# A bitonic network on VectorE in place of the counting sort and scatter of the edges by source, in a four-layer graph network on one core

## The chip, the cores and the metric

The kernel runs on one core of a Trainium2 chip. The metric is the device time of one execution in microseconds (us): the median of three runs. One further execution was taken with the hardware profiler; its trace gives all rows below.

## What is computed

`x` has 50000 nodes of 256 features, and there are 50000 edges `src -> dst` with a weight each. Four residual layers follow one another, each with a LayerNorm. In short:

```python
agg = segment_sum(x[dst], src)                     # layer 1, sums by source
x = layernorm(x + ((agg + x) @ W1 + b1) @ W2 + b2)
...                                                # layer 2: two convolutions, sums by dst
...                                                # layer 3: two weighted hops, sums by src, with edge_weight
...                                                # layer 4: attention between the ends of edge i and node i
```

For the sums by source the edges must stand in order of `src`, each with its `dst` and its weight. For layer 2 they stand in order of `dst` already, which the kernel finds out at run time. Per node the kernel also needs the place where the node's edges end in that order (`src_end`).

## The kernel before

Nodes and edges lie in 128 partitions of T = 392 columns (50176 places, the last 176 padded). A tile is one column of 128, a group is G = 8 tiles, and there are 49 groups; buffers turn over R = 4 groups.

`gnn_stack` (L1892) calls stage after stage. Each stage is one block in which the five engines run their own instruction streams and wait on semaphores; a block ends with a barrier, and the next one begins behind it. What matters here is the front, in this order:

1. `constants` (L182): index ramps, identity and triangular matrices, zeros.
2. `EdgeSort.split` (L332): SP loads `src` (twice, once shifted by one), `dst` and the weights in twelve transfers, and VectorE splits each source into a quotient (`hi`) and a remainder (`lo`) by 392.
3. `EdgeSort.histogram` (L416): how many edges has each node? For each tile ScalarE makes a step function of `hi` (L458), VectorE a one-hot of `lo` (L443), and TensorE multiplies them into one PSUM bank (L469). `prefix` (L369) turns the counts into the places where edges end, and writes `src_end`.
4. `EdgeSort.place` (L481): tile by tile, one-hots, transposes and matmuls find the place of each edge in the order, and GpSimd scatters a record of four words an edge to DRAM with one indirect DMA a tile (L666), 392 in all.
5. `sorted_tables` (L684): one load of the records back (L701); VectorE takes out the other end (`src_other`), the weight, whether an edge has the same source as the one before (`src_same`), and what is needed to mend sums that cross a partition.
6. `edge_phase` "gin_e" (L741): GpSimd gathers the rows of `x` at `src_other`, one indirect DMA a tile (L149); VectorE adds each row to a running sum (L824); from tile 31 on ScalarE copies each sum from one of four PSUM banks to SBUF (L841); SP writes groups of sums to DRAM. Beside it VectorE and TensorE make the histogram by `dst` (L356, L357, L364), and the weights are prepared in groups 0 to 3. VectorE copies the gather indices of a group two groups ahead (L801, by `copy_ahead`, L89).

Then come the node stage of layer 1 (`gin_n`, which gathers at `src_end`) and all other layers. `split`, `histogram` and `place` by source all end before the first gather of `gin_e`, since that needs `src_other`.

Two idioms recur. `then(ins)` lets an instruction raise a semaphore and has the engine wait for it before the next one (a chain); without it, the next instruction may start while the last one drains. `run_groups` (L52) writes out the first four groups and the last one and runs the rest in a hardware loop.

Of the kernel before, what the change touches and what calls it, by code (L numbers as in the profile page):

```python
# [18 lines left out]
F32 = mybir.dt.float32  # L19
F16 = mybir.dt.float16  # L20
BF16 = mybir.dt.bfloat16
I32 = mybir.dt.int32
ALU = mybir.AluOpType
ACT = mybir.ActivationFunctionType
AX = mybir.AxisListType
P = 128
# [4 lines left out]
G = 8  # L31
# [3 lines left out]
ROUND = float(3 << 22)  # L35

# [123 lines left out]
class Core:  # L160


    def __init__(self, nc, s, ctx):
        self.nc, self.s, self.ctx = nc, s, ctx
        T = s.T
        sb = self.sb
        self.iota_free = sb("iota_free", [P, T], F16)
        self.iota_part = sb("iota_part", [P, 1], F32)
        self.node_f = sb("node_f", [P, T], F32)
        self.lower = sb("lower", [P, P], F32)  # L170
        self.before = sb("before", [P, P], F32)
# [4 lines left out]
        self.zero_row = sb("zero_row", [1, D], F32)  # L176

# [4 lines left out]
def constants(nc, c, runs, tables):  # L182

    s = c.s
    with ExitStack() as ctx:
# [3 lines left out]
        part = ctx.enter_context(nc.sbuf_tensor("part_no", [P, 1], I32))  # L189
        iotas = sem("iotas")  # L190
# [3 lines left out]
        zero_put = sem("zero_put")  # L194
        block = ctx.enter_context(nc.Block(no_gpsimd_drain=True))

        @block.gpsimd
        def _(e):
            e.iota(num[:, :], pattern=[[1, s.T]], base=0, channel_multiplier=s.T)
# [16 lines left out]
        def _(e):  # L216
            e.memset(c.ones[:, :], 1.0)
# [3 lines left out]
            e.memset(c.zero_row[:, :], 0.0).then_inc(zeroed, 1)  # L221
# [3 lines left out]
            e.tensor_copy(c.iota_part[:, :], part[:, :])  # L225
# [3 lines left out]

        @block.sync  # L230
        def _(e):
            e.wait_ge(zeroed, 1)

            e.dma_start(runs[s.NP:s.NP + 1, :], c.zero_row[0:1, :]).then_inc(zero_put, 16)
            e.wait_ge(zero_put, 16)


class EdgeSort:
# [3 lines left out]
    def __init__(self, nc, c, name, tabs, rec_dram, ctx):  # L242
# [23 lines left out]
        self.at_ps = [bank(f"at{b}") for b in range(2)]  # L266
# [9 lines left out]
    def split_vector(self, e, sems, weighted=False, key_kept=None, other_kept=None):  # L276
# [20 lines left out]
        e.wait_ge(loaded, 16 * (12 if weighted else 9))  # L297
# [7 lines left out]
        if key_kept is not None:  # L305
            e.tensor_copy(key_kept[:, 0:T], key_i[:, :])
            e.tensor_copy(other_kept[:, 0:T], other_i[:, :])
# [7 lines left out]
    def split_sync(self, e, sems, key_dram, other_dram, weight_dram=None):  # L315
# [6 lines left out]
        if weight_dram is not None:  # L322
            pieces.append((weight_dram, self.tmp, 0))
# [7 lines left out]

    def split(self, key_dram, other_dram, weight_dram=None, key_kept=None, other_kept=None):  # L332

        sems = self.split_semaphores()
        with self.nc.Block(no_gpsimd_drain=True) as block:
            @block.vector
            def _(e):
                self.split_vector(e, sems, weight_dram is not None, key_kept, other_kept)

            @block.sync  # L340
            def _(e):
                self.split_sync(e, sems, key_dram, other_dram, weight_dram)
# [17 lines left out]
    def count_group(self, e, g, b):  # L360

        for t in range(G):
            e.wait_ge(self.first_hot, g * G + (t + 1))
            e.matmul(self.hist_ps[:, 0:self.s.T], self.hot_hi[t][:, :], self.hot_lo[t][:, :],  # L364
                     start=(first(g) and g == 0 and t == 0),
                     stop=(isinstance(g, int) and g == self.s.NG - 1 and t == G - 1),
                     skip_group_check=True).then_inc(self.counted, 1)

    def prefix(self, e, counts=None, counts_done=None):  # L369
# [11 lines left out]
        if counts is None:  # L381
            e.wait_ge(self.counted, T)
            then(e.tensor_copy(count[1][:, :], self.hist_ps[:, 0:T]))
        else:
            e.wait_ge(counts_done, 1)
            then(e.tensor_copy(count[1][:, :], counts[:, 0:T]))
# [5 lines left out]
        then(e.tensor_copy(row_sum[:, :], self.at_ps[0][:, 0:1]))  # L392
# [16 lines left out]
    def totals(self, e):  # L409
# [3 lines left out]
        e.matmul(self.at_ps[0][:, 0:1], self.c.lower[:, :], self.row_sum[:, :], start=True, stop=True  # L413
                 ).then_inc(self.base_done, 1)

    def histogram(self):  # L416

        s, c, sem = self.s, self.c, self.sem
        T, NG = s.T, s.NG
        step = [self.sb(f"step{b}", [P, P], F16) for b in range(G)]  # L420
        differ = self.sb("differ", [P, P], F32)
        stepped, differ_set, running, differed = (sem("stepped"), sem("differ_set"), sem("running"), sem("differed"))
        with self.nc.Block(no_gpsimd_drain=True) as block:
            @block.vector
            def _(e):
                e.tensor_tensor(out=differ[:, 1:P], in0=c.ident[:, 1:P], in1=c.ident[:, 0:P - 1],
                                op=ALU.subtract).then_inc(differ_set, 1)
                e.tensor_tensor(out=differ[:, 0:1], in0=c.ident[:, 0:1], in1=c.ident[:, P - 1:P],
                                op=ALU.add).then_inc(differ_set, 1)
                e.wait_ge(differ_set, 2)  # L430
                e.tensor_scalar(differ[:, :], differ[:, :], 0.5, None, ALU.mult).then_inc(differ_set, 1)

                def body(g, b):
                    if not first(g):
                        e.wait_ge(self.first_hot, (g - R + 1) * G)
                        e.wait_ge(stepped, (g - R + 1) * G)
                    e.tensor_scalar(self.lh[b][:, :, 2], cols(self.hi, g), -1.0, 0.5, ALU.mult, ALU.add)
                    e.tensor_copy(self.lh[b][:, :, 1], cols(self.lo, g)).then_inc(self.lh_ready, 1)
                    e.wait_ge(self.lh_ready, g + 1)
                    for t in range(G):  # L440
                        if later(g):
                            e.wait_ge(self.counted, g * G + (t + 1 - G))
                        e.tensor_scalar(self.hot_lo[t][:, :], c.iota_free[:, :], self.lh[b][:, t, 1:2], None,  # L443
                                        ALU.is_equal).then_inc(self.first_hot, 1)

                run_groups(e, s, body)
                e.wait_ge(self.counted, T)
                e.tensor_copy(self.count[0][:, :], self.hist_ps[:, 0:T]).then_inc(running, 1)
                self.prefix(e, self.at_ps[1], differed)

            @block.scalar
            def _(e):
                def body(g, b):
                    e.wait_ge(self.lh_ready, g + 1)
                    for t in range(G):
                        if later(g):
                            e.wait_ge(self.counted, g * G + (t + 1 - G))
                        e.activation(step[t][:, :], c.iota_free[:, 0:P], ACT.Sign,  # L458
                                     bias=self.lh[b][:, t, 2:3]).then_inc(stepped, 1)

                run_groups(e, s, body)

            @block.tensor
            def _(e):
                def body(g, b):
                    for t in range(G):
                        e.wait_ge(self.first_hot, g * G + (t + 1))
                        e.wait_ge(stepped, g * G + (t + 1))
                        e.matmul(self.hist_ps[:, 0:T], step[t][:, :], self.hot_lo[t][:, :],  # L469
                                 start=(first(g) and g == 0 and t == 0),  # L470
                                 stop=(isinstance(g, int) and g == NG - 1 and t == G - 1),
                                 skip_group_check=True).then_inc(self.counted, 1)

                run_groups(e, s, body)
                e.wait_ge(differ_set, 3)
                e.wait_ge(running, 1)
                e.matmul(self.at_ps[1][:, 0:T], differ[:, :], self.count[0][:, :], start=True, stop=True
                         ).then_inc(differed, 1)
                self.totals(e)

    def place(self):  # L481
# [8 lines left out]
                                                  self.hot_lo)  # L490
        count, offset, hist_ps, at_ps = self.count, self.offset, self.hist_ps, self.at_ps
# [249 lines left out]
def edge_phase(nc, c, name, table, tabs, runs, beside=None, prepare=None, beside_of=None):  # L741
# [5 lines left out]
    with ExitStack() as ctx:  # L747
# [23 lines left out]
        with nc.Block(no_gpsimd_drain=True) as block:  # L771
# [20 lines left out]
            def _(e):  # L792
# [10 lines left out]
                def body(g, b):  # L803
                    copy_ahead(s, g, b, copies)
# [1183 lines left out]
```

## Time and profile before

| | |
|---|---|
| median of 3 runs | 6533.02 us (6530.88 to 6538.38) |
| the profiled execution | 6522.42 us |
| its span, first to last instruction | 6520.7 us |
| busy: TensorE, VectorE, ScalarE, GpSimd | 4213.1, 4261.2, 3627.1, 4526.4 us |
| granted TensorE clock, mean | 0.829 |

Times in rows count from the first instruction. PE is TensorE (PEld its weight loads), DVE VectorE, ACT ScalarE, POOL GpSimd, SP SyncE, whose DMA issues show as SPq. Durations of neighbours on an engine can overlap, so the distance from start to start is what an instruction costs in a sequence.

### The profile page before, as it was taken

What the parts mean: (1) busy time and instruction counts of PE and PEld (TensorE: products, weight loads), DVE (VectorE), ACT (ScalarE), POOL (GpSimd) and SP (SyncE); (2) the same over time, 40 slices, a digit from 0 to 9 for tenths busy, and PEclk for the clock granted to TensorE, in tenths of its full rate; (3) what the DMA queues carried; (4) which work ended last, traced back from release to release, by engine and by line L of the source; (5) the groups of instructions that cost most, each with busy time, mean ns of one, the idle gap of its engine ahead of it and who ended that gap; (6) DMA issues with size and microseconds to landing.
All of it is one profiled execution on the core that took longest, in us unless ns stands there. A gap on an engine that the chain in (4) does not pass through costs nothing. (4 is left out here: it accounts for less than half of the span.)

```text
span 6520.7 us, 108210 instructions
## 1 busy us (share of the span) xinstructions
PE 4213.1 (65%) x19701; PEld 3004.1 (46%) x19701; DVE 4261.2 (65%) x14223; ACT 3627.1 (56%) x9625; POOL 4526.4 (69%) x4722
## 2 busy tenths in 40 slices
PE   8888434499800078830038887998998987666665
PEld 2444200277700056620025556776776776444443
DVE  8888777689844422334458886665666775777776
ACT  8877233266623345533348886565665665555555
POOL 0776777577577777767776665776776776777775
PEclk9999655699955599965569999999999998888887
DMA  0000466699866699966678887888998998455544
GB/s 5 3 4 3 152 206 207 187 292 297 275 201 210 211 270 293 292 211 209 212 243 305 309 311 261 317 319 294 320 317 265 314 315 263 143 161 159 156 156 138
DMA packets 400098, 1435.61 MB, mean 220 GB/s; under 512 B 112686, under 2 KB 169180, under 8 KB 293640
## 3 DMA queue, kind: packets, MB, share of 16 engines
q1 hardware_dynamic: 185912, 936.43, 39.4%
q0 software_dynamic: 213968, 497.09, 28.8%
q14 instruction: 181, 1.48, 0.1%
q8 instruction: 37, 0.61, 0.0%
HBM read 883.37 MB, written 570.66 MB: 223 GB/s over the span
## 5 line engine op out<-in xcount | busy, mean ns | idle before, releaser
L149 POOL DMA_INDIRECT gcn_e_rows<-z,gcn_e_index x784 | 740.7, 945 | 304.8 <-issue 226.5
L1010 PE MATMUL hop_e_out_ps<-w_hop,hop_e_hT 128*128 128x260 f32 x3136 | 830.6, 388 | 0.0
L1295 PE MATMUL gcn_n_out_ps<-w_gcn,gcn_n_hT 128*128 128x256 f32 x3136 | 812.6, 382 | 0.0
L824 DVE SCALAR_TENSOR_TENSOR gcn_e_run_ps<-gcn_e_run_ps,gcn_e_flag,gcn_e_rows 128x256 f32<-128x256 f32 x784 | 386.4, 493 | 576.1 <-DMA gcn_e_rows<-z,gcn_e_index 546.7
L841 ACT ACTIVATE gcn_e_run<-gcn_e_run_ps 128x256 f32<-128x256 f32 x784 | 300.2, 383 | 701.6 <-DVE gcn_e_run_ps L824 655.1
L893 PE MATMUL gcn_e_carry<-gcn_e_run,dst_fix 128*128 128x256 f32 x4 | 2.4, 715 | 1009.6 <-ACT gcn_e_run L841 1009.6
L666 POOL DMA_INDIRECT sorted_src<-src_rec_now,src_pos_now x392 | 376.2, 960 | 309.8 <-DVE src_pos_now L533 194.6
L1010 PEld LDWEIGHTS hop_e_out_ps<-w_hop,hop_e_hT 128*128 128x128 f32 x3136 | 537.3, 191 | 65.7 <-ACT hop_e_hT L1042 10.1
L1295 PEld LDWEIGHTS gcn_n_out_ps<-w_gcn,gcn_n_hT 128*128 128x128 f32 x3136 | 538.8, 192 | 41.1
L1745 PE MATMUL gat_out_ps<-w_gat,gat_hT 128*128 128x260 f32 x1568 | 529.9, 472 | 0.2
L149 POOL DMA_INDIRECT gcn_n_A<-runs,gcn_n_index x424 | 410.7, 969 | 152.8 <-issue 118.6
L1344 ACT ACTIVATE gcn_n_hT<-gcn_n_hT_ps 128x256 f32<-128x256 f32 x784 | 300.2, 383 | 388.7 <-PE gcn_n_hT_ps L1282 388.3
L149 POOL DMA_INDIRECT gin_n_A<-runs,gin_n_index x392 | 383.0, 977 | 160.1 <-issue 111.0
L155 POOL DMA_INDIRECT gcn_n_A<-runs,gcn_n_index x360 | 369.7, 1027 | 172.3 <-issue 91.1
L149 POOL DMA_INDIRECT hop_e_rows<-x,hop_e_index x392 | 370.5, 945 | 160.2 <-issue 113.0
L149 POOL DMA_INDIRECT gin_e_rows<-in_x,gin_e_index x392 | 383.0, 977 | 131.7 <-issue 107.9
L149 POOL DMA_INDIRECT gat_A<-x,gat_index x392 | 370.7, 946 | 146.6 <-issue 117.6
L1282 PE MATMUL gcn_n_hT_ps<-ident,gcn_n_h 128*128 128x128 f32 x1568 | 325.3, 290 | 219.4 <-DVE gcn_n_h L1397 121.0
L893 PEld LDWEIGHTS gcn_e_carry<-gcn_e_run,dst_fix 128*128 128x128 f32 x4 | 1.0, 313 | 1010.4 <-ACT gcn_e_run L841 1010.4
L149 POOL DMA_INDIRECT hop_e_rows<-runs,hop_e_index x392 | 370.5, 945 | 123.8 <-issue 109.3
L149 POOL DMA_INDIRECT hop_n_A<-hops,hop_n_index x392 | 370.7, 946 | 123.5 <-issue 106.6
L149 POOL DMA_INDIRECT gat_L<-scores,gat_index x392 | 370.0, 944 | 119.4 <-issue 117.6
(346 smaller groups left out, 12928.8 us busy)
## 6 DMA issues: line engine op xcount, KB each, us to landing
gcn_n_X<-z SPq DMA_DIRECT2D x98, 1024.0 KB
runs<-gcn_e_run SPq DMA_DIRECT2D x96, 1024.0 KB
x<-gcn_n_O SPq DMA_DIRECT2D x49, 1040.0 KB
hop<-hop_e_made SPq DMA_DIRECT2D x49, 1040.0 KB
hop_e_first_made<-hop SPq DMA_DIRECT2D x49, 1040.0 KB
hops<-hop_e_made SPq DMA_DIRECT2D x49, 1040.0 KB
hop_n_X<-x SPq DMA_DIRECT2D x49, 1040.0 KB
z<-gin_n_O SPq DMA_DIRECT2D x49, 1024.0 KB
```

What stands on the lines that cost most here:

```text
L149: return e.indirect_dma_start(out=out, out_offset=None, in_=table, in_offset=bass.IndirectOffsetOnAxis(ap=index, axis=0))
L155: return e.indirect_dma_start(out=out, out_offset=None, in_=table, in_offset=bass.IndirectOffsetOnAxis(ap=index, axis=0), bounds_check=row ...
L666: e.indirect_dma_start(out=rec_dram[:, :], out_offset=bass.IndirectOffsetOnAxis(ap=pos_now[b][:, t:t + 1], axis=0), in_=rec_now[b][:, t, : ...
L824: e.scalar_tensor_tensor(out=out, in0=before, scalar=flag[b][:, t:t + 1], in1=rows[b][:, t, :], op0=ALU.mult, op1=ALU.add).then_inc(summed, 1)
L841: e.activation(run[b][:, t, :], run_ps[t % RUNS][:, 0:D], ACT.Copy).then_inc(copied, 1)
L893: e.matmul(carry_ps[:, 0:D], tabs["fix"][:, :], run[(NG - 1) % R][:, G - 1, :], start=True, stop=True).then_inc(carried, 1)
L1010: last = e.matmul(out_ps[o][:, 0:WIDE], hT[t % RINGS][:, k, :], weight[:, k, :], start=(k == 0), stop=(k == KC - 1))
L1282: last = e.transpose(hT_ps[o][:, k, :], src[:, k * P:(k + 1) * P], c.ident[:, :])
L1295: last = e.matmul(dst, hT[o][:, k, :], weight[:, k, :], start=(k == 0 and bias is None), stop=(k == KC - 1))
L1344: e.activation(hT[o][:, :, :], hT_ps[o][:, 0:KC, :], ACT.Copy).then_inc(copied, 1)
L1745: last = e.matmul(out_ps[t % 2][:, 0:WIDE], hT[t % 2][:, k, :], weight[:, k, :], start=(k == 0), stop=(k == KC - 1))
```

## The change

The counting sort and the scatter by source go. In their place VectorE sorts the edges itself. Each edge becomes one 32-bit float: the upper 16 bits a code of the source that orders like it, the lower 16 bits the destination. A bitonic network of 65536 places (128 partitions of W = 512 columns, the rest filled with a top value) puts the words in order; the weights move along by masked copies. Words and weights go to DRAM and come back in rows of 392, and the tables are made from them. ScalarE and TensorE count the edges by source with two step functions a tile, 22 groups beside the network and 27 groups in `gin_e`; at group 27 of `gin_e` VectorE makes `src_end` from the counts (`ends`). The edges are loaded in `constants`. Shape checks, memsets and plain plumbing are left out here:

```diff
+W = 512
...
-        constants(nc, c, runs, tables)
-        with ExitStack() as held:
-            sort = EdgeSort(nc, c, "src", by_src, sorted_src, held)
-            sort.split(a["src"], a["dst"], a["edge_weight"], edge_src, edge_dst)
-            sort.histogram()
-            sort.place()
-        sorted_tables(nc, c, "src", sorted_src, by_src)
...
+            constants(nc, c, runs, tables, edges)
+            counts = SourceSort(nc, c, by_src, edges, sorted_src, early)
+            counts.sort()
...
+                    edge_phase(nc, c, "gin_e", a["x"], by_src, runs, beside=sort,
+                               prepare=prepare_weights(nc, c, a, w, prep), beside_of=(a["dst"], a["src"]), counts=counts)
...
+    def then(self, e, *made):
+
+        for ins in made:
+            ins.then_inc(self.link, 1)
+            self.n += 1
+        e.wait_ge(self.link, self.n)
...
+    def exchange(self, e, d):
...
+            v = m[:, :].rearrange("p (b two d) -> p b two d", two=2, d=d)
+            return v[:, :, 0, :], v[:, :, 1, :]
...
+            self.then(e, e.tensor_tensor(out=greater, in0=a, in1=b, op=ALU.is_gt),
+                      e.tensor_copy(kept, mine),
+                      e.tensor_tensor(out=low, in0=a, in1=b, op=ALU.min),
+                      e.tensor_tensor(out=high, in0=a, in1=b, op=ALU.max))
+            self.then(e, e.copy_predicated(mine, greater, other))
+            self.then(e, e.copy_predicated(other, greater, kept))
...
+    def partner(self, e, q):
...
+        self.then(e, e.tensor_scalar(self.now()[:, :], self.now()[:, :], sign, None, ALU.mult))
...
+            return [e.tensor_copy(to[p:p + step, :], of[p ^ step:(p ^ step) + step, :]) for p in range(0, P, step)]
+
+        self.then(e, *swapped(theirs, mine))
...
+            self.then(e, *swapped(carried_theirs, carried))
+            self.then(e, e.scalar_tensor_tensor(out=self.greater[:, :], in0=theirs[:, :], scalar=-1.0, in1=mine[:, :],
+                                                op0=ALU.mult, op1=ALU.is_lt))
+            self.then(e, e.copy_predicated(carried[:, :], self.greater[:, :], carried_theirs[:, :]))
+        self.then(e, e.scalar_tensor_tensor(out=theirs[:, :], in0=theirs[:, :], scalar=-1.0, in1=mine[:, :],
+                                            op0=ALU.mult, op1=ALU.min))
...
+        self.then(e, e.tensor_scalar(self.now()[:, :], self.now()[:, :], sign, None, ALU.mult))
...
+    def turn(self, e):
+
+        self.then(e, e.transpose(self.key[1 - self.at][:, :], self.now()[:, :]))
...
+            self.then(e, e.transpose(self.along[1 - self.along_at][:, :], self.now_along()[:, :]))
...
+    def units(self, e):
...
+        for k in range(1, 10):
+            for j in reversed(range(k)):
+                self.exchange(e, 1 << j)
+                yield
+            x = self.now()
+            if k < 8:
+                self.then(e, self.negate(e, x[:, :].rearrange("p (b d) -> p b d", d=4 << k)[:, :, 1 << k:3 << k]))
...
+        for k in range(10, 17):
+            for q in reversed(range(5, max(5, k - 9))):
+                self.partner(e, q)
+                yield
+            self.turn(e)
+            yield
+            for q in reversed(range(min(5, k - 9))):
+                self.exchange(e, 1 << q)
+                yield
+            self.turn(e)
+            yield
+            for j in reversed(range(9)):
+                self.exchange(e, 1 << j)
+                yield
+            if k < 16:
+                self.then(e, self.negate(e, self.now()[:, :], sign[:, k - 1:k] if k < 15 else sign[:, 6:7]))
+                yield
...
+    def step_tile(self, e, g, b, t):
...
+            e.wait_ge(self.counted, g * G + (t + 1 - G))
+        e.activation(self.step_hi[t][:, :], self.c.iota_free[:, 0:P], ACT.Sign, bias=self.near[b][:, 0, t:t + 1])
+        e.activation(self.step_lo[t][:, :], self.c.iota_free[:, :], ACT.Sign, bias=self.near[b][:, 1, t:t + 1]
+                     ).then_inc(self.stepped, 1)
...
+    def count_tile(self, e, g, t, stop=False):
+
+        e.wait_ge(self.stepped, g * G + (t + 1))
+        e.matmul(self.hist_ps[:, 0:self.s.T], self.step_hi[t][:, :], self.step_lo[t][:, :],
...
+                    for _ in network.units(e):
+                        pass
...
+                    e.dma_start(self.sorted_dram[0:s.NP].rearrange("(p f) -> p f", f=W), word[0:rows, :]).then_inc(stored, 16)
...
+                    e.wait_ge(stored, 16 * 2)
+                    e.dma_start(ordered[:, :], self.sorted_dram[0:s.NP].rearrange("(p t) -> p t", t=T)).then_inc(loaded, 16)
...
                     copy_ahead(s, g, b, copies)
+                    if counts and isinstance(g, int) and g == s.full:
+                        counts.ends(e, prepare[4])
...
+                    if counting:
+                        counts.step_group(e, g + counts.part, (b + counts.part) % R)
                     for t in range(G):
+                        if counting:
+                            counts.step_tile(e, g + counts.part, (b + counts.part) % R, t)
                         late = back(g, b, t, 1)
...
+                            if counting:
+                                counts.count_tile(e, g + counts.part, t, isinstance(g, int) and g == s.full - 1 and t == G - 1)
+                            beside.count_tile(e, g, t)
```

## Rows read from the trace of the kernel before

**Rows 1.** Busy by stage: start:end, length, PE, PEld, DVE, ACT, POOL, clock, DMA, GB/s.
```profile
0.00:142.50 142.50, 112.70 (x398) 38.48 (x398) 121.93 (x538) 115.83 (x393) 2.48 (x13) 0.99 0.02 6
142.50:691.50 549.00, 461.01 (x1962) 254.12 (x1962) 454.13 (x2303) 428.84 (x1372) 376.18 (x392) 0.92 0.03 3
701.75:1208.70 506.95, 213.87 (x469) 53.70 (x469) 367.97 (x1419) 138.09 (x361) 383.04 (x392) 0.51 0.64 209
```
**Rows 2.** Groups by line, POOL's indirect DMAs: busy us, mean ns | idle before, releasers.
```profile
L666 POOL DMA_INDIRECT sorted_src<-src_rec_now,src_pos_now x392 | 376.2, 960 | 309.8 <-DVE src_pos_now L533 194.6 <-issue 115.3
...
L149 POOL DMA_INDIRECT gin_e_rows<-in_x,gin_e_index x392 | 383.0, 977 | 131.7 <-issue 107.9 <-DVE gin_e_index L801 20.7 <-DVE prep_turn_ps L824 2.4
```
**Rows 3.** Timeline from the last scatter to the first gather: start, us, engine, line.
```profile
688.34 0.95 POOL L666 DMA_INDIRECT sorted_src<-src_rec_now,src_pos_now  x1 [0.30 <-issue]
691.55 0.36 SPq L701 DMA_DIRECT2D src_sorted<-sorted_src  x1
695.85 0.15 DVE L720 COPY src_first_key<-src_sorted 128x1 f32<-128x1 f32 x1 [21.43 <-DMA src_sorted<-sorted_src]
697.18 0.85 DVE L727 TENSOR_TENSOR src_same<-src_sorted 128x391 f32<-128x391 f32 x1
699.40 0.34 DVE L737 SCALAR_TENSOR_TENSOR src_fix<-src_row,src_last_key,lower 128x128 f32<-128x128 f32 x1
701.75 1.01 POOL L149 DMA_INDIRECT gin_e_rows<-in_x,gin_e_index  x1 [12.45 <-DVE gin_e_index L801]
```
**Rows 4.** Timeline, start of the kernel: loads of the edges, first block to second.
```profile
3.32 0.23 DVE L227 CAST identh<-ident 128x128 f16<-128x128 f32 x1 [0.36 <-POOL ident L212]
4.30 0.36 DVE L291 CAST src_key_i<-node_f 128x392 int32<-128x392 f32 x1 [0.75 <-PEq L119]
5.79 0.36 SPq L327 DMA_DIRECT2D src_key_i<-in_src  x1
10.03 0.25 SPq L329 DMA_DIRECT2D src_tmp<-in_edge_weight  x1
11.95 0.57 DVE L299 TENSOR_TENSOR src_lo<-src_key_i,src_next_i 128x392 f32<-128x392 int32 x1 [4.37 <-DMA src_tmp<-in_edge_weight]
```
**Rows 5.** DVE timeline: 256 columns, eight in one run and two in a chain.
```profile
5601.78 2.74 DVE L1860 TENSOR_TENSOR gat_prod<-gat_XT,gat_share_ps 128x256 f32<-128x256 f32 x8
...
727.58 0.42 DVE L1617 TENSOR_TENSOR prep_mixed<-w_gat,prep_heads 128x256 f32<-128x256 f32 x1
728.04 0.42 DVE L1619 TENSOR_REDUCE w_gat<-prep_mixed 128x4 f32<-128x256 f32 x1
```
**Rows 6.** DVE timeline of the prefix by source, 392 columns, chained.
```profile
133.92 0.57 DVE L448 COPY src_count<-src_hist 128x392 f32<-128x392 f32 x1 [2.01 <-PE src_hist L469]
...
138.66 0.42 DVE L395 TENSOR_SCALAR src_count<-src_count,src_row_sum 128x392 f32<-128x392 f32 x1
139.12 0.57 DVE L396 TENSOR_TENSOR src_offset<-src_count 128x392 f32<-128x392 f32 x1
139.72 0.36 DVE L398 TENSOR_SCALAR src_tmp<-src_count 128x392 f32<-128x392 f32 x1
...
142.12 0.37 DVE L403 CAST src_end<-src_prod 128x392 int32<-128x392 f32 x1
```
**Rows 7.** Groups by line: one-source copy of 512 columns, reciprocal, square root (ACT).
```profile
L1627 DVE COPY prep_hopT<-prep_turn_ps 128x512 f32<-128x512 f32 x3 | 2.1, 692 | 1.8 <-PE prep_turn_ps L1577 1.8
...
L1499 DVE RECIPROCAL dinv<-degree 128x392 f32<-128x392 f32 x1 | 2.6, 2603 | 0.7 <-PEq L119 0.7
...
L1495 ACT ACTIVATE root<-degree 128x392 f32<-128x392 f32 x1 | 0.5, 529 | 0.0
```
**Rows 8.** ACT timeline: steps of 128 columns in a run; last copies of gin_e.
```profile
18.86 51.50 ACT L458 ACTIVATE src_step<-iota_free,src_lh 128x128 f16<-128x128 f16 x176
...
1208.15 0.66 ACT L841 ACTIVATE gin_e_run<-prep_w_ps 128x256 f32<-128x256 f32 x2 [0.40 <-DVE prep_w_ps L824]
```
**Rows 9.** The page's DMA queues: packets, MB, share of 16 engines.
```profile
q14 instruction: 181, 1.48, 0.1%
```

More of the change, by code:

```diff
@@ L35 @@
 ROUND = float(3 << 22)
+W = 512
+MIDDLE = 25088
+TOP = 3.3e38
 class Shape:
@@ L176, in __init__, with constants @@
         self.zero_row = sb("zero_row", [1, D], F32)
+        self.sign = sb("sign", [P, 14], F32)
     def sb(self, name, shape, dt):
         return self.ctx.enter_context(self.nc.sbuf_tensor(name, shape, dt))
-def constants(nc, c, runs, tables):
+def constants(nc, c, runs, tables, edges):
     s = c.s
+    T = s.T
     with ExitStack() as ctx:
@@ L194, in constants @@
         zero_put = sem("zero_put")
+        padded, link = sem("padded"), sem("const_link")
+        loaded = sem("edges_loaded")
         block = ctx.enter_context(nc.Block(no_gpsimd_drain=True))
@@ L216, in _, with then @@
         def _(e):
+            n = [0]
+            def then(ins):
+                n[0] += 1
+                ins.then_inc(link, 1)
+                e.wait_ge(link, n[0])
+            e.memset(edges["other"][:, 0:T], 0).then_inc(padded, 1)
+            e.memset(edges["weight"][:, :], 0.0).then_inc(padded, 1)
+            e.memset(c.zero_row[:, :], 0.0).then_inc(zeroed, 1)
             e.memset(c.ones[:, :], 1.0)
@@ L220, in _ @@
                 e.memset(table[:, s.T:], 0)
-            e.memset(c.zero_row[:, :], 0.0).then_inc(zeroed, 1)
+            then(e.memset(floors[:, :], 0.0))
             e.wait_ge(iotas, 1)
@@ L224, in _ @@
             e.tensor_copy(c.iota_free[:, :], num2[:, :])
-            e.tensor_copy(c.iota_part[:, :], part[:, :])
+            then(e.tensor_copy(c.iota_part[:, :], part[:, :]))
+            for q in range(7):
+                ins = e.tensor_scalar(floors[:, q:q + 1], c.iota_part[:, :], (2 ** q - 1) / 2, 2.0 ** -q,
+                                      ALU.subtract, ALU.mult)
+            then(ins)
+            then(e.tensor_scalar(floors[:, :], floors[:, :], ROUND, ROUND, ALU.add, ALU.subtract))
+            then(e.scalar_tensor_tensor(out=c.sign[:, 0:7], in0=floors[:, 1:8], scalar=2.0, in1=floors[:, 0:7],
+                                        op0=ALU.mult, op1=ALU.subtract))
+            then(e.tensor_scalar(c.sign[:, 0:7], c.sign[:, 0:7], 2.0, 1.0, ALU.mult, ALU.add))
+            e.tensor_scalar(c.sign[:, 7:8], c.sign[:, 0:1], -1.0, None, ALU.mult)
+            e.tensor_tensor(out=c.sign[:, 8:14], in0=c.sign[:, 0:6], in1=c.sign[:, 1:7], op=ALU.mult)
             e.wait_ge(done, 1)
@@ L231, in _ @@
         def _(e):
+            cut = (P - 1) * T
+            e.wait_ge(padded, 3)
+            for src, dst in ((edges["key_dram"], edges["key"]), (edges["other_dram"], edges["other"]),
+                             (edges["weight_dram"], edges["weight"])):
+                body = src[0:cut].rearrange("(p t) -> p t", t=T)
+                e.dma_start(dst[0:112, 0:T], body[0:112, :]).then_inc(loaded, 16)
+                e.dma_start(dst[112:127, 0:T], body[112:127, :]).then_inc(loaded, 16)
+                e.dma_start(dst[127:128, 0:s.last], src[cut:s.N].rearrange("(a t) -> a t", a=1)
+                            ).then_inc(loaded, 16)
             e.wait_ge(zeroed, 1)
@@ new lines, in words @@
+def words(e, then, key, key_f, other, tmp, word, T):
+    parts = word[:, 0:T].bitcast(U16).rearrange("p (t two) -> p t two", two=2)
+    then(e.tensor_scalar(tmp[:, :], key_f[:, :], -2.0, float(32767 + 2 * MIDDLE), ALU.mult, ALU.add))
+    then(e.scalar_tensor_tensor(out=tmp[:, :], in0=key_f[:, :], scalar=float(MIDDLE), in1=tmp[:, :],
+                                op0=ALU.is_lt, op1=ALU.mult))
+    then(e.scalar_tensor_tensor(out=tmp[:, :], in0=key_f[:, :], scalar=float(MIDDLE - 128), in1=tmp[:, :],
+                                op0=ALU.subtract, op1=ALU.add))
+    then(e.tensor_copy(parts[:, :, 1], tmp[:, :]))
+    then(e.tensor_copy(parts[:, :, 0], other))
@@ L265, in __init__ @@
         self.hist_ps = bank("hist")
-        self.at_ps = [bank(f"at{b}") for b in range(2)]
+        self.at_ps = [None, bank("at1")]
         self.name, self.sb, self.bank = name, sb, bank
@@ L358, in hot_tile, with count_tile, prefix @@
                         ALU.is_equal).then_inc(self.first_hot, 1)
[L360 to L369, printed above, removed]
+    def count_tile(self, e, g, t):
+        e.wait_ge(self.first_hot, g * G + (t + 1))
+        e.matmul(self.hist_ps[:, 0:self.s.T], self.hot_hi[t][:, :], self.hot_lo[t][:, :],
+                 start=(first(g) and g == 0 and t == 0),
+                 stop=(isinstance(g, int) and g == self.s.NG - 1 and t == G - 1),
+                 skip_group_check=True).then_inc(self.counted, 1)
+    def prefix(self, e):
         s, tabs, count, offset, prod, tmp = self.s, self.tabs, self.count, self.offset, self.prod, self.tmp
@@ L379, in then @@
             e.wait_ge(self.link, n[0])
[L381 to L386, printed above, removed]
+        e.wait_ge(self.counted, T)
+        then(e.tensor_copy(count[1][:, :], self.hist_ps[:, 0:T]))
         then(e.tensor_tensor_scan(out=count[0][:, :], data0=self.c.onesT[:, :], data1=count[1][:, :],
@@ L412, in totals @@
         e.matmul(self.at_ps[1][:, 0:1], self.c.onesT[:, 0:P], self.falls[:, :], start=True, stop=True)
-        e.matmul(self.at_ps[0][:, 0:1], self.c.lower[:, :], self.row_sum[:, :], start=True, stop=True
+        e.matmul(self.at_ps[1][:, 1:2], self.c.lower[:, :], self.row_sum[:, :], start=True, stop=True
                  ).then_inc(self.base_done, 1)
[L416 to L479, printed above, removed]
@@ L738, in _, with edge_phase @@
                                        in1=c.lower[:, :], op0=ALU.is_equal, op1=ALU.mult)
-def edge_phase(nc, c, name, table, tabs, runs, beside=None, prepare=None, beside_of=None):
+def edge_phase(nc, c, name, table, tabs, runs, beside=None, prepare=None, beside_of=None, counts=None):
     s = c.s
@@ L885, in _, with body @@
                 if beside:
-                    def body(g, b):
+                    def body(g, b, counting):
                         if prepare and isinstance(g, int) and g in (1, 3):
                             prepare[1][g // 2](e)
-                        beside.count_group(e, g, b)
-                    run_groups(e, s, body)
+                        if isinstance(g, int) and g == s.full:
+                            counts.bases(e, prepare[4])
+                        for t in range(G):
+                            if counting:
+                                counts.count_tile(e, g + counts.part, t, isinstance(g, int) and g == s.full - 1 and t == G - 1)
+                            beside.count_tile(e, g, t)
+                    run_groups(e, s, body, 1)
                 e.wait_ge(copied, T)
```

236 lines of the change are left out of this document (206 added, 30 removed).

## The prediction, made before the changed kernel was run

> **What bounds the kernel now.** I read the busy time by stage first. Up to 142.5 us ScalarE and VectorE make the histogram by source; up to 691.5 us the place of each edge is found and scattered, with VectorE at 83% and TensorE at 84%; then `gin_e` runs for 507 us with GpSimd at 76% [rows 1]. The groups by line show what that last share means: 392 gathers keep GpSimd 383.0 us busy, and 107.9 us more lie in their own issue [rows 2], 1.25 us a tile; with the small waits for indices the stage runs at 506.95 / 392 = 1.29 us a tile. So GpSimd's issue bounds `gin_e`, and nothing in it can start before `src_other` is known. The timeline shows the joint: last scatter 688.34, records loaded from 691.55, tables from 695.85 to 699.74, first gather 701.75 [rows 3]. All 701.75 us stand bare on the path, and the change replaces them. What comes behind moves as a whole unless `gin_e` itself gets longer.
>
> **The front taken out** is worth 701.75 us: twelve loads, the split, the histogram, the places, 392 scatters on GpSimd, the reload and the tables.
>
> **The start put in.** SP now issues nine loads, behind a memset and a ramp of some 1.9 us, at (10.03 - 5.79) / 11 = 0.39 us each; the data of the last was there 1.7 us after its issue, and a new block began 0.75 us after the old one's last work [rows 4]. The zeroed row of `runs`, which used to go first on SP, now stands behind the nine and lands about as late as they do. That makes 1.9 + 3.5 + 0.3 + 1.7 + 0.75 = 8.1 us. Twelve VectorE operations on 392 columns for split and words, 0.3 to 0.6 each [rows 6], make 5.3. The network begins at 13.4.
>
> **The network.** From `units`: 45 exchanges for k up to 9; for k of 10 to 16 another 25 in turned form and 63 plain, so 133; 14 turns; 3 partner steps; 16 sign steps. All of it is on VectorE, in one chain, and nothing hides it. Durations: a two-source operation on 256 columns takes 0.42; chained it costs 0.46 from start to start, in a run without waits (2.74 - 0.42) / 7 = 0.33 [rows 5]. A one-source operation takes 0.36 at 392 columns and a two-source one 0.57 [rows 6], so 0.53 ns a column less; at 256 that gives 0.29, and 0.21 in a run.
> An exchange is compare 0.33, copy 0.21, minimum 0.33, maximum 0.46, then two masked copies, each chained. The trace has no masked copy. Its bounds are the one-source copy, 0.33 chained, and a two-source operation that reads words 16 bytes apart: `src_same` takes 0.85 for 391 columns [rows 3] against 0.57 for words side by side [rows 6], 0.18 more at 256, so 0.64. It has two inputs of 256 columns each, so I take the row nearest, 0.46. The exchange costs 1.33 + 0.92 = 2.25, all 133 cost 299.
> At distance 1, 23 exchanges touch every second word. Bounds: no surcharge, or the 0.18 of the 16-byte row on each of the six instructions. I take the surcharge, since these single words resemble that row more than the contiguous one: 23 x 1.1 = 25. At distance 2 and above words stand at least in pairs; I take none there, at most 21 x 1.1 = 23 for distance 2. The Trainium skill (Vector Engine (DVE) Microarchitecture Reference, Measured stream behaviour on trn2) says that a port keeps its full rate only on runs of two or more adjacent 4-byte words, and gives up to 2.5 ns a column for single ones; by it distance 1 would cost some 25 us more still, as an estimate.
> The trace has no transpose on VectorE either. Bounds for 512 columns: 0.42 as a one-source operation (0.36 + 120 x 0.53 ns) and 1.06 at the 16-byte rate (0.69 + 512 x 0.72 ns). I take the copy of 512 columns at one a cycle, 0.69 [rows 7], chained 0.73: 28 x 0.73 = 20. A partner step has two sign multiplies (0.52 with the pointer surcharge of 0.06, L395 against L398 [rows 6]), 4 or 8 quarter or half copies at 0.46 and three two-source operations at 0.73: 5.1 once, 6.9 twice, 19. The sign steps: ten instructions at 0.33 and seven at 0.52, 7.
> Sum 299 + 25 + 20 + 19 + 7 = 370. These are some 880 instructions in a straight line. Fetching code shows as 181 packets at 0.1% of 16 engines [rows 9], 0.6 us each; 20 more, if all stood bare, cost 12. I take none.
>
> **Behind the network** two stores, a wait, two loads: the edges' loads took 0.7 and 1.7 for issue and landing, so 4.8 for both ways; at most twice the 4.3 of the record load [rows 3], 8.6. I take 5. The tables and the step to the first gather stay like before, 3.9 + 2.0 [rows 3]. First gather at 13.4 + 370 + 5 + 5.9 = 394, that is 307 earlier. ScalarE's and TensorE's 22 groups of counting (176 tiles of some 0.85, 150) lie beside the network and cost nothing; without that cover they would cost just those 150.
>
> **`gin_e` with the counts in it.** For 27 groups ScalarE adds two steps a tile. 128 columns cost 51.50 / 176 = 0.29 [rows 8]; 392 columns took 0.53 [rows 7], and I take 0.55 with the bias; the copy of the sum costs 0.28 (0.66 - 0.38 [rows 8]). That is 1.12, with the small copies of a group 1.17, under the gathers' 1.29: hidden, with 10% to spare. VectorE waits for the copy of four tiles back, which is then done. TensorE was busy 214 of 507 us [rows 1]; 216 more matmuls at about 0.5 make 322: hidden. `ends` at group 27 is like the prefix, 133.92 to 142.49, 8.6 us [rows 6], during which VectorE adds no rows and copies no indices. Behind it are GpSimd's gathers of group 30; it still has indices for groups 28 and 29, some 20 us, and VectorE, 73% busy, catches up: 0, with that cover gone 8.6. The rest of the kernel reads the same tables: 0.
>
> **Sum.** 6522.4 - 307 = 6215 against the profiled execution, which lies 10.6 under the median; against the median of 6533.0: **6226 us**.
>
> **Rivals.**
> *ScalarE becomes the bound of `gin_e`.* If both steps cost the 0.53 of 392 columns and nothing overlaps the copy's 0.38, a tile takes 1.44. From tile 32, when the copies begin, to 215 that is 184 x 0.15 = 28: 6254. For it: the small margin, and that ScalarE waits for each sum between its steps. Against: the runs in rows 8 do overlap.
> *The chain is dearer.* Masked copies at 0.64 instead of 0.46 add 266 x 0.18 = 48: 6274. As much comes if an instruction in a run costs what it costs in a chain (0.12 for each of three, 133 times, 48). Against: rows 5 have the run of eight at 0.33. The Trainium skill (VectorE: DVE Perf Modes, The DRAIN you can't avoid) says that leaving out semaphores between operations gains nothing; by that rule it would be 6274, while the rows here show 0.33 against 0.46.
> *The chain is cheaper.* Masked copies as one-source ones: 266 x 0.13 = 35 less, 6191; without the surcharge at distance 1 also 6166.
> *Slower than before.* The masked copy is the one new operation that runs 266 times in a row, and it decides from 307 / 266 = 1.15 us more each, at about 1.6 us. The reciprocal shows that VectorE has operations at such prices: 2.60 for 392 columns [rows 7], 5.2 ns a column above a two-source one, 1.33 more at 256. At that price 266 x 1.33 = 354 come on top: 6580. Against: a select needs no iteration, and every other row lies at 0.5 to 1.8 ns a column.
>
> **How the numbers follow.** The forecast case has 0.58, the dearer chain 0.15, the cheaper one 0.13, ScalarE's bound 0.12, slower 0.02. The range from 6185 to 6300 takes in 6191, 6254 and 6274 with some of the fetches, stores and `ends` on top, and leaves out the sum of several surcharges, both savings together, and the slower case. A difference of 0.2% (13 us) is what can be told from no change here; all cases but the last save over 230 us, so faster has 0.97, within 0.2% 0.01, slower 0.02.
>
> **What would show it.** First gather near 394 us; masked copies near 0.42 in duration; 133 exchanges at 2.25 with those of distance 1 near 3.4; transposes near 0.7; `gin_e` still near 507 us from first gather to last sum, ScalarE there about 70% busy. It is wrong if the masked copies come near 0.64 or above, if idle time between chained instructions exceeds some 0.04 us, if ScalarE releases VectorE's sums in `gin_e`, or if GpSimd waits for indices behind group 27.

## The result and the profile after

The changed kernel takes 6314.14 us (median of 4 runs, 6310.34 to 6325.99); the kernel before, on the same chip, 6531.95. The ratio is 0.9668, with a 95% interval from 0.9651 to 0.9685. That is 218 us faster, but 88 us above the forecast of 6226 and 14 above the top of its range.

The gain that was forecast did arrive at the joint where it was expected. The timeline of the changed kernel from the last masked copy to the first gather (start, us, engine, line):

```profile
387.32 0.72 DVE L327 COPY_PREDICATED edge_weight<-sort_greater,sort_kept 128x256 f32<-128x256 int32 x1
388.13 0.31 SPq L570 DMA_DIRECT2D sorted_src<-network_word  x1
391.67 0.43 SPq L575 DMA_DIRECT2D src_weight<-sorted_src  x1
394.34 0.36 DVE L552 CAST src_other<-network_ordered 128x392 int32<-128x392 uint16 x1 [5.53 <-DMA src_weight<-sorted_src]
399.62 1.11 POOL L153 DMA_INDIRECT gin_e_rows<-in_x,gin_e_index  x1 [395.81 <-DVE gin_e_index L1072]
```

It starts at 399.62 instead of 701.75 [rows 3], 302.1 earlier. To see why 218 of 302 are left (212 between the two profiled executions), compare the distance from the first gather of a stage to that of the next. There are nine such distances; seven of them, and the last stage, kept their length to within 6 us. `gin_e` grew by 5.8 (540.9 to 546.7), and one stage that the change does not touch, `gcn2_n` (the node stage of the second convolution), grew by 91.6. Busy time by stage of the kernel before, of `gcn2_n` alone (start:end, length, PE, PEld, DVE, ACT, POOL, clock, DMA, GB/s):

```profile
3343.78:3967.26 623.48, 488.29 (x2352) 338.47 (x2352) 532.26 (x1813) 482.38 (x1226) 400.58 (x392) 0.98 0.82 298
```

The same view of the changed kernel, of the network, of `gin_e` from first gather to last sum, and of `gcn2_n`:

```profile
12.94:388.04 375.10, 88.45 (x175) 18.10 (x174) 358.73 (x878) 145.93 (x389) 0.00 (x0) 1.00 0.00 0
399.62:910.00 510.38, 281.19 (x687) 67.83 (x687) 375.55 (x1427) 298.94 (x840) 386.86 (x392) 0.54 0.63 207
3039.05:3754.10 715.05, 504.99 (x2352) 353.32 (x2352) 533.36 (x1813) 483.81 (x1226) 396.89 (x392) 0.91 0.73 260
```

`gcn2_n` issues the same instructions, and VectorE is busy 533 us in both. Only its length differs. So the time is idle time. (The granted TensorE clock, a mean over the stage, fell as well, from 0.98 to 0.91, and TensorE was busy 16.7 us longer; the first experiment has both back, so that comes with the waits and does not cause them.) The waits of VectorE over 200 us of this stage say in front of what the time was lost (engine, tile, line <- releaser: us in total, times, longest):

```profile
DVE gcn_n_index L1653 <- issue: 32.1, 4, 8.2
DVE gcn_n_O L1695 <- PE gcn_n_out_ps L1577: 10.4, 34, 0.6
```

Four waits of 8 us, "issue", that is for nothing that the profile shows. The copy of indices at L1653 is the first VectorE operation of each turn of the hardware loop (four groups a turn, 57.9 us now, 48.7 before). GpSimd waits behind it for its indices:

```profile
POOL gcn_n_A L159 <- DVE gcn_n_index L1653: 58.7, 13, 10.1
```

One more view has moved: the queue on which code comes in. In the window of `gcn2_n` the queue q14 carried 11 packets before and 59 after (the page's whole had 181 before [rows 9] and has 135 now):

```profile
q14 instruction: 59, 0.48, 0.2%
```

The raw records place 5 packets of 8192 bytes in each of the loop's turns. Each turn fetches its code again.

The theory to test was therefore that the change put some 880 straight instructions ahead and took loops away, so that all VectorE code behind it moved to other places in the instruction stream, and the 279 instructions of `gcn2_n`'s loop (counted in the trace, register and semaphore instructions included) came to lie where they no longer stay loaded. The rivals: the tables in DRAM stand elsewhere (the table of the sorted edges is half as long), or the data or SBUF addresses differ.

### The profile page after: what moved, and what is told of

It reads as the page before. It is cut to its first block and busy times, and to the rows that moved or that the text cites. A ratio compares the mean times of both kernels' runs of the same rounds, so it can differ in the third digit from the quotient of the medians.

```text
span 6308.7 us, 94034 instructions
## 1 busy us (share of the span) xinstructions
PE 3814.0 (60%) x17737; PEld 2757.1 (44%) x17737; DVE 4069.1 (65%) x12317; ACT 3399.7 (54%) x8743; POOL 4152.4 (66%) x4331
## 5 line engine op out<-in xcount | busy, mean ns | idle before, releaser
L1577 PE MATMUL gcn_n_out_ps<-w_gcn,gcn_n_hT 128*128 128x256 f32 x3136 | 827.6, 388 | 0.0
L2038 PE MATMUL gat_hT_ps<-ident,gat_A 128*128 128x128 f32 x784 | 195.8, 340 | 381.8 <-DMA gat_L<-scores,gat_index 381.5
```

The source lines that it names most:

```text
L1577: last = e.matmul(dst, hT[o][:, k, :], weight[:, k, :], start=(k == 0 and bias is None), stop=(k == KC - 1))
L2038: last = e.transpose(hT_ps[t % 2][:, k, :], A[b][:, t, k * P:(k + 1) * P], c.ident[:, :])
```

## The experiments

The chips differ by half a per cent, so ratios to the kernel before on the same chip are compared; times of stages are from one trace each. In the expectations `gcn2_n` is counted from the last gather of the stage ahead of it, 14.6 us earlier than in the tables here (638 there is 623 here, 730 is 715).

**Sixteen places later.**

```diff
...
+            for j in range(16):
+                e.memset(filler[:, j:j + 1], 0.0)
             e.reciprocal(out=tabs["dinv2"][:, :], in_=tabs["degree"][:, :])
```

> The changed kernel with 16 small VectorE memsets of an unused tile put in front of the two reciprocals of the degrees, so that every VectorE instruction behind them stands 16 places later; nothing else differs. Theory (code placement): the 8 us gap that VectorE shows once in each turn of gcn2_n's loop comes from fetching its 279 instructions again, because of where they start in the instruction stream; 16 places later they fit and the gap goes. gcn2_n from its first gather to the first of hop1 falls from 730 us to about 638, as before the change, and the whole from 6314 to 6314 - 91 + 1 = about 6224. Rivals (DRAM or SBUF placement of the tables, other index values): the gap stays, 730 us and 6315. First gather stays near 400 us by all.

Measured: ratio 0.9539, interval 0.9523 to 0.9555. First gather at 399.67. The gap is gone (the waits of VectorE over 200 us of the stage no longer list L1653), and `gcn2_n` is what it was:

```profile
3032.38:3653.58 621.20, 489.48 (x2352) 338.67 (x2352) 532.83 (x1813) 482.80 (x1226) 399.50 (x392) 0.98 0.83 299
```

Sixteen one-column memsets made the kernel 1.3% faster (0.9668 to 0.9539). q14 fell to 85 packets, 50 fewer than in the changed kernel: five for each of the loop's ten turns. This fits the theory of the code, and data as a cause falls, since the data is the same.

**A hundred and twelve places later**, the same edit with 112.

> As before with 112 memsets instead of 16. The theory of code placement has two forms. Form A, pieces of about 128 instructions of which few are held (in the straight run of the network a packet of code came every 54 us, that is every 130 instructions): the loop's head, three instructions ahead of a piece's end in the changed kernel, is moved to some 19 ahead of one, still touches one piece more than at 16 places, and the gap of about 8 us a turn is back (less where the 19 instructions cover part of the second fetch): gcn2_n 700 to 730 us, the whole 6290 to 6320. Form B, pieces of twice that length: the loop lies in two pieces, no gap, gcn2_n 638 us, whole about 6226. Rivals without code: 730 us and 6316.

Measured: 0.9658 (0.9639 to 0.9677), `gcn2_n` 702.82 us, q14 at 135 packets. The stall is back, as form A said, and in the form that it said. VectorE's timeline of one turn:

```profile
3193.69 0.17 DVE L1653 COPY gcn_n_index<-dst_end 128x8 int32 x1 [3.13 <-issue]
3193.80 0.17 DVE L1661 COPY gcn_n_factor<-dst_present 128x8 f32 x1
...
3194.78 0.47 DVE L1695 SCALAR_TENSOR_TENSOR gcn_n_O<-gcn_n_Y,gcn_n_factor,gcn_n_out_ps 128x256 f32<-128x256 f32 x1
3198.48 0.43 DVE L1705 BATCH_NORM_STATS2 gcn_n_stats<-gcn_n_O 128x6 f32<-128x256 f32 x1 [3.23 <-issue]
```

The 8 us have split in two: 3.1 in front of the loop's first operation, and 3.2 some 19 instructions further on, at an operation that has nothing to do with indices. In the changed kernel the two lay 3 instructions apart and showed as one gap of 8.2. The shift by 112 moved the second wait by 16 instructions, and 112 + 16 = 128: what pieces of 128 instructions would do. A wait that moves through the program when code is shifted, and hits another operation, is a wait for code; SBUF addresses fall with it: the unused tile lives in the short stage of the degrees alone, so in both runs every other tile lies where it lay in the changed kernel.

**The table in DRAM at its old size.**

```diff
-        sorted_src, sorted_dst = dram("sorted_src", (2 * s.NP,)), dram("sorted_dst", (s.NP, 4))
+        sorted_src, sorted_dst = dram("sorted_src", (4 * s.NP,)), dram("sorted_dst", (s.NP, 4))
```

> The changed kernel with the table of the sorted edges in DRAM allocated at its old size, four words an edge instead of two, so that all later tables stand where they stood before the change; the instructions are the same. Theory (code placement): nothing changes, gcn2_n 730 us, whole 6314. Rival (placement of the tables in DRAM): gcn2_n 638 us, whole about 6222.

Measured: 0.9695 (0.9675 to 0.9714), `gcn2_n` 716.5 us. The placement in DRAM falls as a cause.

**The stall put into the kernel before**, with 66 memsets at the same place.

> The kernel before the change with 66 memsets in front of the reciprocals of the degrees. Form A of the code placement (pieces of about 128 instructions): gcn2_n's loop, which starts about 203 instructions further on in its piece than in the changed kernel and fits, is moved to where it touches one piece more; its turns grow by 5 to 9 us, gcn2_n from 638 to 690 to 735 us, the whole from 6532 to 6585 to 6630. Form B (pieces of twice that length): it still fits, 638 us and 6533. Rivals without code: 638 us and 6533.

Measured: ratio 1.0156 (1.0136 to 1.0177), 100 us slower than itself. The same view of the stage:

```profile
3333.00:4042.55 709.55, 516.58 (x2352) 360.40 (x2352) 535.24 (x1813) 484.08 (x1226) 398.98 (x392) 0.91 0.73 262
```

q14 rose from 181 to 231 packets, again by 50. So the loss is no property of the change: it comes with the place where the loop starts. Form B, pieces of twice the length, falls with this run and the one with 112: by it both fit.

**Masked copies at short distances.** The trace of the changed kernel has them at two prices (VectorE's timeline): first an exchange at a distance of 4 or more, then the beginning of the last one, at distance 1. This run and those after it build on the kernel with 16 memsets.

```profile
366.40 0.43 DVE L322 TENSOR_TENSOR sort_greater<-sort_key_too 128x256 int32<-128x256 f32 x1
366.74 0.29 DVE L323 COPY sort_kept<-edge_weight 128x256 f32<-128x256 f32 x1
366.94 0.42 DVE L324 TENSOR_TENSOR network_word<-sort_key_too 128x256 f32<-128x256 f32 x1
367.28 0.42 DVE L325 TENSOR_TENSOR network_word<-sort_key_too 128x256 f32<-128x256 f32 x1
367.73 0.45 DVE L326 COPY_PREDICATED edge_weight<-sort_greater,edge_weight 128x256 f32<-128x256 int32 x1
368.21 0.45 DVE L327 COPY_PREDICATED edge_weight<-sort_greater,sort_kept 128x256 f32<-128x256 int32 x1
368.70 0.43 DVE L322 TENSOR_TENSOR sort_greater<-network_word 128x256 int32<-128x256 f32 x1
...
385.22 0.43 DVE L322 TENSOR_TENSOR sort_greater<-sort_key_too 128x256 int32<-128x256 f32 x1
385.57 0.29 DVE L323 COPY sort_kept<-edge_weight 128x256 f32<-128x256 f32 x1
385.77 0.42 DVE L324 TENSOR_TENSOR network_word<-sort_key_too 128x256 f32<-128x256 f32 x1
386.10 0.42 DVE L325 TENSOR_TENSOR network_word<-sort_key_too 128x256 f32<-128x256 f32 x1
386.56 0.73 DVE L326 COPY_PREDICATED edge_weight<-sort_greater,edge_weight 128x256 f32<-128x256 int32 x1
```

```diff
...
-            greater = self.greater[:, 0:W // 2].rearrange("p (b d) -> p b d", d=d)
-            kept = self.kept[:, :].rearrange("p (b d) -> p b d", d=d)
+            greater, kept = halves(self.greater)[0], halves(self.kept)[0]
```

> On top of the 16 memsets: the comparison's result and the kept weights lie in tiles as wide as the data and are written and read with the same steps as the data, instead of packed side by side in half the width. In the changed kernel a masked copy of 256 columns takes 0.43 us at distances of 4 and more, and 0.73 at distances 1 and 2, where two-source operations still take 0.42. Theory (the mask packed and the data in steps don't match): they fall to 0.43, 44 exchanges x 2 x 0.30 = 26 us; first gather from about 400 to 374, the whole from 6200 (this kernel's parent on an earlier chip) to 6174. Rival (a masked copy into single words or pairs is dearer by itself): 0.73 stays, first gather 399 to 403, the whole unchanged.

Measured: 0.9536 (0.952 to 0.9552), first gather at 399.16, and the masked copies at distances 1 and 2 still take 0.73. The theory of the mismatch fell. What makes the masked copies dear is not settled; it is not the layout of the mask or of the kept half.

**A wait behind every operation of an exchange.**

```diff
-            self.then(e, e.tensor_tensor(out=greater, in0=a, in1=b, op=ALU.is_gt),
-                      e.tensor_copy(kept, mine),
+            self.then(e, e.tensor_tensor(out=greater, in0=a, in1=b, op=ALU.is_gt))
+            self.then(e, e.tensor_copy(kept, mine))
...
```

> On top of the 16 memsets: in each exchange compare, copy, minimum and maximum each wait for the one before by a semaphore, instead of the four going in a run with one wait behind them. The prediction's rival: a chained operation costs 0.12 more than one in a run, three times in 133 exchanges, 48 us; first gather at 448. The rule of the Trainium skill (VectorE: DVE Perf Modes, The DRAIN you can't avoid), that leaving out semaphores between operations gains nothing: first gather at 400.

Measured: 0.9611 (0.9592 to 0.963), first gather at 449.49, 49.8 later for 399 added waits: 0.125 us each. The durations are the same (0.43, 0.29, 0.43, 0.42), only the starts move apart, and that is why a busy share doesn't show it. The prediction's price for a chain holds. By the rule of the Trainium skill (VectorE: DVE Perf Modes, The DRAIN you can't avoid) there would be no difference; the 49.8 us measured here decide against it.

**All groups counted beside the network.** `part` becomes the number of all groups, and `gin_e` has no counting steps.

> On top of the 16 memsets: all 49 groups are counted beside the network (392 tiles x 0.85 = 333 us of ScalarE, under the network's 375), none in gin_e; the step that makes the ends stays at group 27. Theory (ScalarE, 90% busy while it counts in gin_e, costs little there): gin_e from its first to its last gather goes from 505 us to 503 or 504, the whole by 0 to 3 us. Rival (ScalarE's two more steps a tile are what made gin_e longer by 5.8): gin_e goes back to 501 and the whole falls by 4 to 6. If ScalarE falls behind beside the network, the first gather is not later but the ends are.

Measured: 0.9539 (0.952 to 0.9558), the same ratio as the kernel with 16 memsets; first gather at 399.96, `gin_e` from first to last gather 505.7 us against 503.9. ScalarE, though busy 90% of the time while it counts in `gin_e` (72.10 of 80 us from 520 to 600 in the changed kernel), cost nothing that can be seen. By the rival 501 and a whole shorter by 4 to 6 us were due; the theory's 503 or 504 did not come either, and kernels with the same `gin_e` differ by up to 3.3 us (below). So the rival has nothing for it, but a cost of 2 or 3 us could not be told.

**The ends behind the network too.**

> As the run with all counts beside the network, and the ends too are made there, behind the last exchange while the sorted edges go out to DRAM and back. That trip takes VectorE 6.3 us (388.0 to 394.3), the ends 9 us: first gather 3 to 4 us later, about 403; gin_e from first to last gather 501, as before the change (its pause of some 2 us at group 28 is gone). Net 0 to 3 us less. Rival: counting beside the network slows VectorE's chain there (the same tiles aren't shared, so by nothing that the trace shows): first gather later than 405.

Measured: 0.9555 (0.9536 to 0.9574), first gather at 402.79 (3.1 later), `gin_e` 503.4 where 501 was expected. Nothing is won. Where `gin_e`'s 5.8 us come from stays open: kernels with the same `gin_e` differed by up to 3.3 (503.9 and 500.6 in the run with the waits).

**An independent operation between any two that depend on each other.** After the chained run a saving could be priced: each exchange still had three waits on the operation just ahead.

```diff
...
+            n = self.n
+            after(n - 1, lambda: e.tensor_tensor(out=greater, in0=a, in1=b, op=ALU.is_gt))
+            after(n, lambda: e.tensor_copy(kept, mine))
+            after(n, lambda: e.tensor_tensor(out=low, in0=a, in1=b, op=ALU.min))
+            after(n + 2, lambda: e.copy_predicated(mine, greater, other))
+            after(n + 2, lambda: e.tensor_tensor(out=high, in0=a, in1=b, op=ALU.max))
+            after(n + 4, lambda: e.copy_predicated(other, greater, kept))
...
```

> On top of the 16 memsets: in each exchange the six operations stand in the order compare, copy, minimum, first masked copy, maximum, second masked copy, each waits only for what it reads, which is the operation before last, and the comparison's result has two halves in turn, so that one independent operation lies between any two that depend on each other. Theory (a wait on the operation just ahead costs 0.12 us, one on an earlier operation nothing, as the chained run showed with 50 us for 3 waits in 133 exchanges): the three waits that each exchange still has go, 133 x 3 x 0.125 = 50 us; first gather at 350 us, the whole at 0.9539 - 50/6530 = 0.946 of the kernel before. Rival (two masked copies among the others cost the same wherever they stand, or a wait costs whatever it waits for): first gather at 400, ratio 0.954. gcn2_n stays at 622 us by both, since the loop lies in few pieces of code in this kernel too.

Measured: 0.9453 (0.944 to 0.9466), 6144.87 us against 6495.44 of the kernel before on that chip, faster than both kernels. VectorE's timeline of one exchange:

```profile
315.25 0.43 DVE L330 TENSOR_TENSOR sort_greater<-sort_key_too 128x256 int32<-128x256 f32 x1
315.59 0.29 DVE L331 COPY sort_kept<-edge_weight 128x256 f32<-128x256 f32 x1
315.79 0.42 DVE L332 TENSOR_TENSOR network_word<-sort_key_too 128x256 f32<-128x256 f32 x1
316.13 0.44 DVE L333 COPY_PREDICATED edge_weight<-sort_greater,edge_weight 128x256 f32<-128x256 int32 x1
316.46 0.42 DVE L334 TENSOR_TENSOR network_word<-sort_key_too 128x256 f32<-128x256 f32 x1
316.80 0.44 DVE L335 COPY_PREDICATED edge_weight<-sort_greater,sort_kept 128x256 f32<-128x256 int32 x1
317.13 0.42 DVE L330 TENSOR_TENSOR sort_greater<-network_word 128x256 int32<-128x256 f32 x1
...
344.70 1.12 POOL L153 DMA_INDIRECT gin_e_rows<-in_x,gin_e_index  x1 [340.88 <-DVE gin_e_index L1086]
```

The exchange takes 1.88 us from start to start instead of 2.30. First gather at 344.70: 55 earlier where 50 were expected, since three waits saved 0.42 and not 0.375.

## Why the prediction missed

**The step that failed** is "The rest of the kernel reads the same tables: 0". It asked what data later stages read, and not where their code lies. In its place the runs showed 91.6 us more in `gcn2_n`, whose loop fetched its code again in each of ten turns; without that, in the run with 16 memsets, the kernel takes 0.9539 of the time before, which is 6231 us of 6532 where 6226 was forecast. The working came near when it took up the 181 packets of code [rows 9], and priced them by number, 0.6 us each and 20 more. The number was no guide: the total fell by 46 while the cost rose. What counts is whether a loop fetches in every turn. That could have been asked of the trace before: from 142.5 to 691.5 us, where the places by source are found, lie 110 of the 181 packets, so a loop of that kernel did refetch, and VectorE waited there, in front of the first copy of a turn (waits of VectorE from 300 to 500 us):

```profile
DVE src_lh L540 <- issue: 13.2, 5, 2.9
```

With that row, a loop of 279 instructions further down and some 880 straight ones put ahead of it, a rival "another loop comes to lie badly" could have been stated, at 10 turns x 2.9 us or more, an estimate from that longest wait.

The Trainium skill (Runtime: NRT & Kernel Launch, Instruction fetch mechanics) says that most engines hold two pages of 256 instructions, read ahead in order, and that a taken branch to a page outside them stops until it is fetched. The stop is what the traces show (2.5 to 3.7 us behind the branch); the length is not: the packets of 8192 bytes, one for 126 to 128 instructions of the network, and the runs with 112 and 66 memsets go with pieces of half that size.

**The front.** 302.1 against 307: held to within 5 us, in part by the luck told below. The network took 375.1 us (12.94 to 388.04) where 370 was forecast.

**The exchange.** 2.25 was forecast and 2.30 measured at the long distances, 89 x 2.30 = 205. The masked copy was taken at 0.46 chained; it takes 0.43 to 0.45, chained 0.48.

**The surcharge at distance 1** had the right size by accident. Forecast: 0.18 on each of six instructions at distance 1, 25 us. Measured: none on compare, copy, minimum and maximum (0.42, 0.29 and 0.42 in the rows above), at any distance; 0.3 on each masked copy at distances 1 and 2, 44 x 2 x 0.3 = 26 us. The row of words 16 bytes apart was the wrong neighbour for 8-byte steps. The rule of the Trainium skill on single words (Vector Engine (DVE) Microarchitecture Reference, Measured stream behaviour on trn2) would have added 25 us more by the prediction's estimate; the rows do not show them at this step.

**The transposes** (0.71 us, 0.69 forecast, 28 of them) and the way from the end of the network to the first gather (388.04 to 399.62, 11.6 us, 10.9 forecast) held.

**`gin_e`.** Hidden as forecast to within 6 us: VectorE never waited for ScalarE's copies by more than 0.6 us. ScalarE was busy 299 of 510 us, 59% where 70% was named. The ends (686 to 695 us) cost GpSimd no wait for indices above 0.3 us; one gather there stood 1.81 us ahead of the next, where 1.25 is usual.

**The rivals.** The dearer chain was right in its price for a wait and wrong that a run pays it. The cheaper chain fell too: a masked copy costs 0.48 chained, not 0.33. The masked copy at the reciprocal's price and ScalarE as the bound fell.

## What to carry to other kernels

When a change adds or removes many instructions on an engine, ask for each later loop on that engine how many instructions a turn has, and look for code packets and "issue" waits in front of a turn's first operation; the one of 279 here fitted or not by where it started, and 16 small instructions ahead of it moved it back. In a chain of short dependent operations on VectorE, put one independent operation between each two that depend on each other: the wait then costs nothing. And compare the two traces stage by stage, untouched stages too: the loss began more than 2100 us behind the end of `gin_e`, the last stage that was changed.

## What the runs showed of the hardware beyond what was expected

- A VectorE loop of 279 instructions ran at 48.7 us a turn or at 56 to 58.5, by its place alone. The fetches went in packets of 8192 bytes; in the straight run of the network one came every 54 us, 126 to 128 instructions of the trace. The stalls fit pieces of 128 instructions: a loop that touches three of them stays loaded, one that touches four refetches five packets a turn. By these counts a loop of 279 = 2 x 128 + 23 instructions touches four from 22 of 128 starting places, one in six, an estimate: the changed kernel stood badly rather than the kernel before well.
- A wait on the operation just ahead costs 0.125 us on VectorE at 256 columns (49.8 us for 399); with waits on the operation before last alone an exchange fell from 2.30 to 1.88 us, so these cost nothing.
- Two-source operations on words 8 bytes apart go at the full rate (0.42 for 256 columns), masked copies don't (0.73 against 0.44), nor do they on pairs of words 16 bytes apart (0.73).
